# A ring of gathered rows: awaited by half edge blocks, and laid half a block further round so that its copies stay contiguous

### What is the reference?

```python
_o = jnp.argsort(dst, stable=True)
src, dst = src[_o], dst[_o]

def _mean_agg(h, src, dst, deg):
    summed = jax.ops.segment_sum(h[src], dst, num_segments=N_NODES)
    return summed / deg[:, None]

x = _layernorm(x + _L0_gnn_ref(x, src, dst, ...))          # three SAGE layers
x = _layernorm(x + _L1_gnn_ref(x, edge_index, ...))        # two GCN layers
x = _layernorm(x + _L2_gnn_ref(x, src, dst, ...))          # GIN: x + relu(mlp(x + segment_sum(x[src], dst)))
x = _layernorm(x + _L3_gnn_ref(x, src, dst, edge_attr_32, ...))  # messages from pairs of rows, summed, then an MLP
```

### What does the change do?

Node block m now waits in two steps. Its first group waits for the second half (4 tiles) of edge block m-1, its second group for the first half of edge block m. For that the row semaphores are split by halves. The passes with two windows wait for these directly. In the passes with copies, copy set m now covers the second half of edge block m-1 and the first half of edge block m; every tile is put half a block (4 slots) further round the ring, so that these eight tiles lie side by side. Copy set 0 covers four tiles, and there is a new last set for node block 49, also of four tiles. The check in the setup that a tile's edges lie in the awaited range is tightened to match. In the Update pass the computed messages are placed by the same shift. The names of the semaphores of the Messages and Update passes change as well.

```diff
@@ -431,10 +432,10 @@
                 step(V.tensor_scalar(sc_i[:, 7, :], sc_i[:, 2, :], 5, None, ALU.logical_shift_left))
                 step(V.tensor_scalar(sc_i[:, 6, :], sc_i[:, 2, :], 6, None, ALU.logical_shift_left))
 
-                step(V.tensor_scalar(sc_i[:, 1, :], sc_i[:, 0, :], 4, 3, ALU.logical_shift_right, ALU.logical_shift_left))
+                step(V.tensor_scalar(sc_i[:, 1, :], sc_i[:, 0, :], 3, 2, ALU.logical_shift_right, ALU.logical_shift_left))
                 step(V.tensor_copy(sc[:, CC, :], sc_i[:, 1, :]))
                 step(V.tensor_tensor(sc[:, DD, :], sc[:, A, :], sc[:, CC, :], ALU.subtract))
-                step(V.tensor_scalar(sc[:, CC, :], sc[:, DD, :], float(2 * ET - 2), None, ALU.is_gt))
+                step(V.tensor_scalar(sc[:, CC, :], sc[:, DD, :], float(2 * HT - 2), None, ALU.is_gt))
                 step(V.tensor_tensor(sc[:, B, :], sc[:, B, :], sc[:, CC, :], ALU.add))
                 step(V.tensor_scalar(sc[:, CC, :], sc[:, DD, :], float(-ET), None, ALU.is_lt))
                 step(V.tensor_tensor(sc[:, B, :], sc[:, B, :], sc[:, CC, :], ALU.add))
...
@@ -444,8 +445,9 @@
                 step(V.tensor_reduce(viol[0:32, 1:2], sc[:, B, :], AX.X, ALU.add))
                 V.tensor_tensor(viol[:, 2:3], viol[:, 0:1], viol[:, 1:2], ALU.add).then_inc(S("viol"), 1)
 
-                step(V.tensor_scalar(sc_i[:, 1, :], sc_i[:, 3, :], 1.0, None, ALU.add))
-                step(V.tensor_scalar(sc_i[:, 4, :], sc_i[:, 3, :], RING - 1, None, ALU.bitwise_and))
+                step(V.tensor_scalar(sc_i[:, 1, :], sc_i[:, 3, :], float(HT), None, ALU.add))
+                step(V.tensor_scalar(sc_i[:, 4, :], sc_i[:, 1, :], RING - 1, None, ALU.bitwise_and))
+                step(V.tensor_scalar(sc_i[:, 1, :], sc_i[:, 3, :], float(HT + 1), None, ALU.add))
                 step(V.tensor_scalar(sc_i[:, 5, :], sc_i[:, 1, :], RING - 1, None, ALU.bitwise_and))
                 step(V.tensor_tensor(sc_i[:, 6, :], sc_i[:, 6, :], sc_i[:, 4, :], ALU.add))
 
...
@@ -658,7 +663,9 @@
 
         pool.sem_inc(S("passed"), 1)
 
-    def slot_rows(s, W, pitch):
+    def slot_rows(t, W, pitch):
+
+        s = (t + HT) % RING
         return ring[:, s * pitch:s * pitch + W]
 
     LEAD = 3
...
@@ -669,10 +676,11 @@
         def block(m, v, i, c):
             if v % 4 == 0 and (not isinstance(c, int) or c >= 2):
                 pool.wait_ge(S("ix"), landed("ix", c - 2))
-            if not isinstance(m, int) or m >= 2:
-                pool.wait_ge(S(f"rows{v % 2}"), landed(f"rows{v % 2}", i - 1, ET))
             n = ET // len(parts)
             for k, summed in enumerate(parts):
+                name = f"rows{v % 2}{k * n // HT}"
+                if k * n % HT == 0 and (not isinstance(m, int) or m >= 2):
+                    pool.wait_ge(S(name), landed(name, i - 1, HT))
                 if not isinstance(m, int) or m >= LEAD:
 
                     pool.wait_ge(S(summed), before(m - (LEAD - 1)))
...
@@ -681,7 +689,7 @@
                     at = v * ET + t
                     pool.indirect_dma_start(
                         out=slot_rows(at, W, pitch), out_offset=None, in_=table,
-                        in_offset=bass.IndirectOffsetOnAxis(ap=ix_now[:, at:at + 1], axis=0)).then_inc(S(f"rows{v % 2}"), 16)
+                        in_offset=bass.IndirectOffsetOnAxis(ap=ix_now[:, at:at + 1], axis=0)).then_inc(S(name), 16)
 
         for m in range(min(RB, EB)):
             block(m, m, m // 2, m // 4)
...
@@ -882,20 +890,22 @@
 
 
             for u in range(2):
-                sp.wait_ge(S(f"rows{u}"), landed(f"rows{u}", (EB + 1 - u) // 2 - 1, ET))
+                for h in range(2):
+                    sp.wait_ge(S(f"rows{u}{h}"), landed(f"rows{u}{h}", (EB + 1 - u) // 2 - 1, HT))
             for buf, ix in self.next_lists:
                 sp.dma_start(buf[:, :], ix[:, 0:2 * IX]).then_inc(S("next_lists"), 16)
 
-        rows_signal, rows_dmas, lists = "rows", ET, 1
+        rows_signal, rows_dmas, lists = "rows", HT, 1
 
         def next_index(self, sp, m, i, v):
 
             if v % 4 == 2 and exists(m + 6):
                 c = m // 4 if isinstance(m, int) else self.chunk
                 for k in range(2):
-                    name = f"{self.rows_signal}{k}"
-                    sp.wait_ge(S(name), landed(name, i, self.rows_dmas))
-                    sp.sem_inc(S("copying"), 1)
+                    for h in range(2):
+                        name = f"{self.rows_signal}{k}{h}"
+                        sp.wait_ge(S(name), landed(name, i, self.rows_dmas))
+                        sp.sem_inc(S("copying"), 1)
                 if not isinstance(c, int) or c >= 1:
                     sp.wait_ge(S("ix"), landed("ix", c - 1, self.lists))
                 self.load_index(sp, c + 2)
...
@@ -1010,30 +1020,41 @@
         lead = 3
         SKEW_DMAS = 3 * (SKEWS - 1)
 
-        def rows_in(self, pe, m, i, u):
-            if not has_edges(m):
+        def parts_of(self, m, i, u):
+
+            return ([(m - 1, i + u - 1, 1 - u, 1)] if exists_before(m) and has_edges(m - 1) else []), [(m, i, u, 0)] if has_edges(m) else []
+
+        def rows_in(self, pe, m, i, u, q):
+
+            if not self.two_windows:
+                if q == 0:
+                    pe.wait_ge(S(f"skew{u}"), landed(f"skew{u}", i, self.SKEW_DMAS))
                 return
-            if self.two_windows:
-                pe.wait_ge(S(f"rows{u}"), landed(f"rows{u}", i, ET))
-            else:
-                pe.wait_ge(S(f"skew{u}"), landed(f"skew{u}", i, self.SKEW_DMAS))
-
-        def rows_landed(self, sp, m, i, u):
-
-            sp.wait_ge(S(f"rows{u}"), landed(f"rows{u}", i, ET))
+            if not exists_before(m):
+                q = 1
+            for e, n, v, h in self.parts_of(m, i, u)[q]:
+                pe.wait_ge(S(f"rows{v}{h}"), landed(f"rows{v}{h}", n, HT))
+
+        def rows_landed(self, sp, e, n, v, h):
+
+            sp.wait_ge(S(f"rows{v}{h}"), landed(f"rows{v}{h}", n, HT))
 
         def skewed(self, sp, m, i, u):
 
 
 
-            if self.two_windows or not has_edges(m):
+            if self.two_windows or not exists(m):
                 return
-            self.rows_landed(sp, m, i, u)
-            sp.sem_inc(S("copying"), 1)
+            before_half, own_half = self.parts_of(m, i, u)
+            for e, n, v, h in before_half + own_half:
+                self.rows_landed(sp, e, n, v, h)
+                sp.sem_inc(S("copying"), 1)
             if not isinstance(m, int) or m >= 2:
                 sp.wait_ge(S("agg0"), before(m - 1))
             sp.sem_inc(S("copying"), 1)
-            W, at = self.pitch, (m % RB) * ET
+            W = self.pitch
+            at = (m % RB) * ET + (0 if before_half else HT)
+            tiles = HT * (len(before_half) + len(own_half))
             last = (at + (RING - 1)) % RING
 
             def ring_of(k, slot, n):
...
@@ -1041,7 +1062,7 @@
 
             for k in range(1, SKEWS):
                 low = k * STEP
-                for a, b, to, source, n in ((low, P, at, at, ET), (0, low, at, at + 1, ET - 1), (0, low, last, at, 1)):
+                for a, b, to, source, n in ((low, P, at, at, tiles), (0, low, at, at + 1, tiles - 1), (0, low, last, at, 1)):
                     sp.dma_start(arena[a:b, ring_of(k, to, n)], arena[a:b, ring_of(0, source, n)]).then_inc(S(f"skew{u}"), 16)
 
         def places(self, m, q):
...
@@ -1061,8 +1082,7 @@
 
             if not exists(m):
                 return
-            if q == 0:
-                self.rows_in(pe, m, i, u)
+            self.rows_in(pe, m, i, u, q)
             pe.wait_ge(S(f"hot{q}"), now(m))
             self.bank_free(pe, m, q)
             sums(pe, range(q * GT, q * GT + GT), lambda j, n: self.bank(u, q)[:, (j % GT) * D:(j % GT + n) * D],
...
@@ -1678,9 +1698,8 @@
         def collect_chunk(self, pe, m, i, u, c, places):
             if not exists(m):
                 return
-            if c == 0:
-                self.rows_in(pe, m, i, u)
             if c % 2 == 0:
+                self.rows_in(pe, m, i, u, c // 2)
                 pe.wait_ge(S(f"hot{c // 2}"), now(m))
             pe.wait_ge(S(f"mean{c}"), before(m))
             W = self.pitch
...
@@ -2277,7 +2288,7 @@
 
             n = m + 2
             ve.wait_ge(S(f"mmm{h}"), now(n))
-            nc.vector.tensor_tensor(tiles3(ring[:, bass.ds((n % RB) * (ET * D) + h * HT * D, HT * D)]),
+            nc.vector.tensor_tensor(tiles3(ring[:, bass.ds(((n + h) % RB) * (ET * D) + (1 - h) * HT * D, HT * D)]),
                                     tiles3(ps[6 + h], P)[:, :, 0:D], row(bm2r, D, HT), ALU.add).then_inc(S(f"msum{h}"), 1)
 
         def messages(self, ve, m, windows):
...
@@ -2407,16 +2418,14 @@
             self.wait_former(pe, "sum", kind, c, m, windows)
             tile_products(pe, tq[s], (wm2 if kind == "m" else wu2)[:, :], ps[6 + s]).then_inc(S(f"{kind}mm{s}"), 1)
 
-        def rows_landed(self, sp, m, i, u):
-
-            for h in range(2):
```

(46 more changed lines are left out.)

### Where does the old version spend its time?

One profiled execution on the slowest core, in us unless ns is written; L12 is line 12 of the kernel. 1 busy time (PEld: TensorE's weight loads), 2 busy tenths in 40 slices (PEclk: granted clock), 3 DMA queues, 4 the chain that ended last, 5 costly groups with the idle time before them and its releaser, 6 DMA issues. The chain is left out here.

```text
span 6311.3 us, 116107 instructions
## 1 busy us (share of the span) xinstructions
PE 4540.2 (72%) x31493; PEld 3997.7 (63%) x31494; DVE 3269.8 (52%) x6692; ACT 2786.7 (44%) x7100; POOL 3326.5 (53%) x3162
## 2 busy tenths in 40 slices
PE   2899997999968886888744444777536666666667
PEld 1888886998968886888644443666425544444456
DVE  4444555777746765555556663665513333333335
ACT  0555554454446664333246663555413222222234
POOL 2444444777556664666466654665454445444540
PEclk9999998999989998999866667888867877787889
DMA  1677774666656665666545553665412222222222
GB/s 45 213 235 224 231 232 163 228 225 221 212 172 221 225 219 168 224 221 228 197 139 162 160 168 113 182 179 175 129 40 76 72 71 67 72 74 71 78 67 83
DMA packets 490329, 991.07 MB, mean 157 GB/s; under 512 B 156822, under 2 KB 246966, under 8 KB 470969
## 3 DMA queue, kind: packets, MB, share of 16 engines
q1 hardware_dynamic: 389368, 872.44, 40.9%
q0 software_dynamic: 100800, 116.72, 8.8%
HBM read 452.18 MB, written 380.15 MB: 132 GB/s over the span
## 5 line engine op out<-in xcount | busy, mean ns | idle before, releaser
L753 PE MATMUL ps_all<-arena 128*128 x16000 | 2165.0, 293 | 921.6 <-DMA arena<-arena 438.8
L753 PEld LDWEIGHTS ps_all<-arena 128*128 128x128 f32 x16000 | 2100.0, 210 | 1012.2 <-issue 1007.5
L682 POOL DMA_INDIRECT arena<-n_t,ix_now x784 | 905.3, 1155 | 563.3 <-issue 397.4
L682 POOL DMA_INDIRECT arena<-y_t,ix_now x784 | 829.2, 1058 | 547.5 <-issue 369.9
L1132 ACT ACTIVATE arena<-bytes 128x2048 f32<-128x2048 uint8 (+1 forms) x300 | 476.3, 1617 | 334.6 <-DMA bytes<-pairs_d 205.8
L682 POOL DMA_INDIRECT arena<-x_rows,ix_now x392 | 398.8, 1017 | 424.9 <-PE ps_all L753 294.7
L682 POOL DMA_INDIRECT arena<-x_t,ix_now x392 | 395.2, 1008 | 309.4 <-issue 197.4
L1667 PE MATMUL ps_all<-w,tp 128*128 128x128 f32 x4000 | 498.0, 278 | 74.5 <-ACT store_b L1810 66.8
L1667 PEld LDWEIGHTS ps_all<-w,tp 128*128 128x128 f32 x4000 | 475.2, 192 | 112.1 <-issue 106.4
L2344 ACT ACTIVATE tp<-ps_all 128x512 f32<-128x512 f32 x298 | 173.1, 593 | 799.9 <-remote 565.6
L2261 POOL DMA_INDIRECT store_a<-x_t,ix_now x200 | 196.7, 983 | 428.2 <-DMA ix_dst<-dst_ix 252.1
(11 more groups left out here) (212 smaller groups left out, 8011.9 us busy)
## 6 DMA issues: line engine op xcount, KB each, us to landing
x_t<-store_a SPq DMA_DIRECT2D x150, 512.0 KB
s_t<-store_a SPq DMA_DIRECT2D x50, 1024.0 KB
n_t<-store_b SPq DMA_DIRECT2D x50, 1024.0 KB
load_a<-s_t SPq DMA_DIRECT2D x50, 1024.0 KB
bytes<-pairs_d SPq DMA_DIRECT2D x100, 512.0 KB
y_t<-store_b SPq DMA_DIRECT2D x100, 512.0 KB
load_b<-x_t SPq DMA_DIRECT2D x100, 512.0 KB
arena<-arena SPq DMA_DIRECT2D x147, 192.0 KB
```

Source lines behind the costliest of these rows:

```text
L682: pool.indirect_dma_start(out=slot_rows(at, W, pitch), out_offset=None, in_=table, in_offset=bass.IndirectOffsetOnAxis(ap=ix_now[:, at:at ...
L753: last = pe.matmul(out(j, 2) if wide else out(j, 1), hot, both(rows) if wide else rows, start=(k == 0), stop=(k == n - 1))
```

### How long did it take before?

| what | value |
|---|---|
| time, median of 3 | 6317.23 us (6307.19 to 6318.79) |
| profiled execution, its own time | 6313.03 us |
| its span | 6311.3 us |
| mean granted TensorE clock | 0.864 of full |
| busy: PE / DVE / ACT / POOL | 4540.2 / 3269.8 / 2786.7 / 3326.5 us |
| PE idle before line 753, ended by the ring copies | 438.8 us, 63 times |
| the same in Gcn2 (3100 to 3800 us) | 285.0 us, 31 times |
| the same in Gin (3810 to 4520 us) | 110.8 us, 27 times |
| stretch from the first sum of the pass to its end: Sage0, Sage1, Sage2, Gcn1, Gcn2, Gin, Update | 879, 731, 677, 663, 660, 687, 1621 us |

### What did the forecast say?

The prediction took SyncE's own copy queue to hold Gcn2's steady period, leaving gains only at pass starts. From 6317 us it took 22 us for earlier starts and added 5 us for last copy sets: 6300 us, range 6278 to 6320.

### What happened to the run time?

The kernel needs nearly the same time, 0.32% more.

The changed kernel took 6337.09 us (median of 38 runs), the kernel before 6316.28 us beside it (38 runs): a ratio of 1.0032, 95% interval 1.0024 to 1.0040. It is slower by about 20 us, and the time lies above the predicted range. One run of the kernel before, of 10948 us, stood far apart from all others and isn't in the ratio. The profiled execution took 6339.64 us, with a span of 6337.9 us and a mean granted clock of 0.863 (before 0.864). The two spans differ by 26.6 us, a little more than the medians.

A forecast was written before the change was run, and what follows sets the result against it.

The forecast's parts named there:

- 22 us gained at the starts of seven passes: First sums start earlier: 5 us each in Sage0, Sage1, Gcn2 and Gin, 2 us together in Sage2, Gcn1 and Update.
- nothing for the steady part: Steady part of every pass: no gain, since gathers run three blocks ahead and SyncE waited for rows only 13.5 us.
- the copies' period in Gcn2: SyncE's queue in Gcn2: nine copies take 10.2 to 11.0 us of issue, sets follow after 14.0 us; this stays.
- The new last copy set costs 5 us: End of copied passes: about 10 us of issue each, mostly hidden; 2 to 3 us in Gcn2 and in Gin.
- The way to the other side: Last copy sets add their full 10 us in four passes, starts given back behind other waits: about 6340 us; slower 0.12.

### Why was the prediction wrong?

**The failed step: 22 us gained at the starts of seven passes.** The prediction took an earlier first sum (5.0 us where the sum needs four gathers in place of eight) for time saved. The starts moved much as forecast: 3.8 us earlier in Sage0, 3.5 in Sage1, 1.9 in Sage2, 5.5 in Gcn2 and 3.5 in Gin, with Gcn1 0.2 and Update 3.0 us later, about 15 us over all seven passes. But an earlier first sum isn't an earlier block. At the start of Sage0, Sage1 and Gcn2 GpSimd issues 24 to 26 gathers in one burst of 31 to 35 us, and beside it an engine goes through a crawl (SyncE in Sage0, TensorE in the other two): TensorE then issues a single matmul per 1 to 3 us with nothing awaited. In Sage1 this crawl ends 3 to 4 us after the burst's last gather in both kernels, whenever the first sum began, and block 0 ends 71.5 us (before) and 71.7 us (after) behind the previous pass. In Gcn2 the second sum, which used to start just behind the burst, now starts inside it and crawls: block 1 takes 23.3 us in place of 11.3, and ends 5.9 us later than before. At the end of block 3 (the fourth) the seven passes together are 11.3 us behind, in place of 22 ahead. On the second chip the changed kernel was 12.1 us behind there, against the kernel with only the semaphores split; on the third, with the old names, it was 1.2 us behind the kernel with only the names merged. How much is lost by then varies; in no pair was any gain left. The profile before showed the crawl: behind the first sum of Sage1 stand single matmuls each with 1 to 3 us of "issue" before it, but I read only the first sum's line.

**The second failed step: nothing for the steady part.** The prediction had the copies' period in Gcn2 stay, and from it put nothing for blocks 4 to 43 of any pass. In Gcn2 that was right: 522.1 us before and 523.1 us after for these 40 blocks (the single spacing of 14.0 us that it quoted was one of many, the mean is 13.05 us). But in Sage0 they took 11.4 us longer, in Update 16.7 us, and over all passes 22.7 us. The 26.6 us between the two traces are made up so: 11.3 us up to the end of block 3 where -22 us was forecast, 22.7 us in the middle where nothing was, -6.7 us in the last six blocks where 5 us was, and under 1 us elsewhere.

**Main cause.** The measured slowdown (ratio 1.0032, 1.0024 to 1.0040) comes mainly with the passes whose ring copies may start half a block earlier. With these passes alone changed the ratio was 1.0022 (1.0009 to 1.0034), and with only the semaphores split 1.0000 (0.9985 to 1.0015), on the same chip. The largest part that every trace shows lies in Sage0, the first of these passes. Counted from the start of the program, it ended at 998.6 us in the changed kernel and at 985.3 us in the one before, 13.3 us apart. On the second chip it ended at 1004.7 and 1000.8 us in the two kernels with early copies and at 991.3 and 990.3 us in the two without; on the third chip at 1006.5 us with early copies and at 993.7, 994.3 and 997.2 us without. The last two of these have the rows in their new place in the ring, and only the copies made to wait as late as before. So in Sage0 9 to 12 us go with the earliness, and at most 3.5 us with the place in the ring.

**What of the cause isn't shown.** That the earliness costs the whole 20 us is argued and not shown. With the copies alone made to wait as late as before, the kernel had a ratio of 0.9999 (0.9984 to 1.0015). But the changed kernel wasn't run on that chip, and its nearest relative there, with the old semaphore names, had 1.0015 (1.0002 to 1.0029), which overlaps. With every wait for rows as late as before the ratio was 1.0009 (0.9998 to 1.0021), so a share of the ring's new place isn't excluded either. The merged names alone gave 1.0002 (0.9991 to 1.0014), the half-block waits of the passes without copies alone 1.0012 (0.9996 to 1.0027). Neither is a loss that can be measured.

How the earlier copies lengthen Sage0 stays open. TensorE's largest group of products in its 40 middle blocks (busy us, mean ns, then idle before them and what ended it), before:

```profile
L1667 PE MATMUL ps_all<-w,tp 128*128 128x128 f32 x2560 | 320.9, 279 | 63.6 <-ACT store_b L1810 58.4 <-issue 4.3
```

and after:

```profile
L1687 PE MATMUL ps_all<-w,tp 128*128 128x128 f32 x2560 | 318.9, 278 | 74.5 <-ACT store_b L1829 57.8 <-issue 16.5
```

In this pair the growth is "issue". It isn't the mark of early copies, though: with late copies the same group shows 73.9 us of idle time, 16.1 us of it "issue", and with early copies and the old names 77.2 us, 3.5 us of it "issue". On the second and third chips the middle of Sage0 took 699.8 to 704.9 us in the three kernels with early copies and 691.1 to 695.5 us in the five without. Update's middle gained 16.7 us in the first pair, but with 1421 to 1442 us in the eight kernels of the other chips it doesn't separate the two kinds. So about half of the difference between the traces is placed in a pass, none of it at a line, and the other half is open.

**"The new last copy set costs 5 us": mis-sized, it costs about nothing.** The last six blocks of Sage0 took 98.2 us after and 97.0 before, those of Gcn2 68.2 and 72.8, of Gin 64.7 and 69.2, of Update 119.6 and 121.9. The way to the other side that the prediction named as strongest (last sets at their full 10 us in four passes, the starts given back behind other waits, about 6340 us) came near the time by luck. Its own terms make 6317 + 40 = 6357 us, the last set had no part in the loss, and the starts were given back to the crawl and not to another wait.

### What carries over to other kernels?

A start that is made earlier pays only if the instructions behind it can run at their pace. Before costing such a gain, look past the first instruction that moves, to the end of the first block, for lines with a count of one and microseconds of "issue" before each; if they are tied to another engine's burst of gathers, as here, moving the start makes the crawl longer, or pulls into it work that used to run behind it. When a chain of small parts makes up a change, a run that puts back only the waits and leaves layout and code as they are separates most for its price. With an effect of a third of a per cent it has to stand beside the full change on the same chip, or its interval decides nothing; here the time of one pass, read from every trace, said more than the times of the kernels.

### What did the runs show of the hardware?

The crawl itself was not expected. It ends with the burst of gathers, whenever the sum began. In Sage1 block 0 is a sum of 64 matmuls; in all ten traces the first 45 to 50 ran at full pace, and then the crawl began. TensorE was back at its pace 24.6 to 24.9 us after the first sum in the five kernels whose burst ended 20.7 to 20.8 us after it, and 29.2 to 30.2 us after it in the five whose burst ended 26.0 to 26.1 us after it: 3.2 to 4.1 us behind the burst's last gather in all ten.

A burst alone doesn't make a crawl. In Gcn2 of the kernel before, GpSimd issued 24 more gathers from 3171.7 to 3205.7 us, and TensorE did the 32 matmuls of block 2 in 5.19 us and those of block 3 in 6.25 us beside them.

SyncE crawls too, at the entry of its loop. In Sage0 it went at 0.7 us or a multiple for each instruction, register instructions too, from 140.3 to 151.0 us in the changed kernel and until 148.7 us in the kernel before, while TensorE did nothing. GpSimd's burst of 26 gathers had ended at 144 us in both. The last of SyncE's copies of block 1 had been issued by 138.2 us in the changed kernel, 5.4 us sooner than before, and the sum of block 1 still began 2.3 us later, at 155.3 in place of 153.0 us. How much later isn't steady: this sum began at 154.1 to 156.2 us in the other three traces with early copies and at 153.1 to 156.6 us in the five others without.

Crawls are not bound to the first run through a piece of code. In Update TensorE crawls in the steady loop, once per four blocks. In the changed kernel one goes from 5216.2 to 5244.9 us beside a burst of 32 gathers from 5198.9 to 5239.6 us, in the kernel before one from 5201.9 to 5234.2 us beside a burst from 5188.4 to 5229.3 us. These end 5 us behind the burst.

What the engines wait for in a crawl no trace here shows. The Trainium skill, "Runtime: NRT & Kernel Launch", section on instruction fetch mechanics, says that a taken branch to a page outside the window of two forces a fetch by DMA before execution goes on. A stall at the entry of a loop would fit that. That it goes on for 10 to 30 us, an instruction at a time, and ends with GpSimd's burst, is not in that rule. The traces speak against it as the reason: the queues that carry instructions moved 1.93 MB in 162 packets in the whole span of the changed kernel, none of them in the crawls named here, and none at all from 4846 to 6197 us, the stretch in which Update's crawls come back every four blocks.
